# A decoder layer: the transfers of the row maxima issued by ScalarE instead of SyncE

**Profiler page.** One profiled execution on the slowest core, in us unless ns is written; L12 is line 12 of the kernel. 1 busy time (PEld: TensorE's weight loads), 2 busy tenths in 40 slices (PEclk: granted clock), 3 DMA queues, 4 the chain that ended last, 5 costly groups with the idle time before them and its releaser, 6 DMA issues. The chain is left out here.

```text
span 792.9 us, 14311 instructions
## 1 busy us (share of the span) xinstructions
PE 674.6 (85%) x5256; PEld 619.0 (78%) x5256; DVE 478.2 (60%) x1013; ACT 320.1 (40%) x704; POOL 231.7 (29%) x257
## 2 busy tenths in 40 slices
PE   6567988879957899988999899998888894989986
PEld 4455766767747799988999889998888884978876
DVE  4543556637633576775777766767667765555543
ACT  4133545436624344453344434543344333243331
POOL 7112424314422122212312212212232313142332
PEclk9888999989967999998999999998999996989898
DMA  7766264463004000000000000000000000000000
GB/s 251 226 170 203 80 214 126 138 170 95 15 6 155 0 2 1 14 14 0 0 0 13 13 0 0 0 0 1 1 1 1 2 1 1 28 1 28 0 26 28
DMA packets 25679, 40.11 MB, mean 51 GB/s; under 512 B 2336, under 2 KB 11424, under 8 KB 25632
## 3 DMA queue, kind: packets, MB, share of 16 engines
q1 hardware_dynamic: 25632, 39.49, 16.1%
HBM read 24.67 MB, written 14.68 MB: 50 GB/s over the span
## 5 line engine op out<-in xcount | busy, mean ns | idle before, releaser
L1059 DVE TENSOR_REDUCE neg_max<-bank 128x2 f32<-128x512 f32 (+1 forms) x96 | 65.4, 690 | 83.6 <-PE bank L1519 52.7
L376 PE MATMUL bank<-slots_hl,whhT_hl 128*128 128x256 f32 x864 | 113.6, 291 | 0.0
L1762 PE MATMUL bank<-attn_hl,vg_hl 128*128 128x256 f32 x864 | 110.7, 289 | 1.3 <-ACT attn_hl L687 1.2
L376 PEld LDWEIGHTS bank<-slots_hl,whhT_hl 128*128 128x128 f32 x864 | 108.8, 195 | 1.0
L1762 PEld LDWEIGHTS bank<-attn_hl,vg_hl 128*128 128x128 f32 x864 | 106.3, 196 | 1.8 <-ACT attn_hl L687 1.4
L723 ACT ACTIVATE pT<-bank 128x512 f32<-128x512 f32 x96 | 57.0, 597 | 71.4 <-PE bank L1532 54.6
L573 POOL TENSOR_SCALAR_AFFINE_SELECT pT<-pT 128x512 f32<-128x512 f32 x64 | 40.7, 638 | 117.2 <-ACT pT L723 117.2
L646 POOL TENSOR_TENSOR slots_hl<-slots,slots_hl 128x512 fp32r<-128x512 f32 x16 | 20.5, 1282 | 137.3 <-ACT slots_hl L687 137.3
L673 POOL TENSOR_TENSOR hid_hl<-hid,hid_hl 128x512 fp32r<-128x512 f32 x32 | 40.8, 1285 | 57.6 <-ACT hid_hl L687 57.6
L376 PE MATMUL bank<-x2T_hl,keys_hl 128*128 128x256 f32 x384 | 54.0, 298 | 0.0
L376 PEld LDWEIGHTS bank<-x2T_hl,keys_hl 128*128 128x128 f32 x384 | 51.3, 205 | 0.2
(11 more groups left out here) (185 smaller groups left out, 1398.3 us busy)
## 6 DMA issues: line engine op xcount, KB each, us to landing
q_rows<-q_hl SPq DMA_DIRECT2D x24, 256.0 KB
k_rows<-k_hl SPq DMA_DIRECT2D x24, 256.0 KB
q_op<-q_rows SPq DMA_DIRECT2D x32, 192.0 KB, 3.2
k_op<-k_rows SPq DMA_DIRECT2D x16, 384.0 KB, 5.1
xT_in<-in_xT_dram SPq DMA_DIRECT2D x4, 512.0 KB, 5.1
x_in<-in_x_dram SPq DMA_DIRECT2D x8, 256.0 KB, 5.9
c_in<-in_ctx_dram SPq DMA_DIRECT2D x8, 256.0 KB, 2.6
out_dram<-y_out SPq DMA_DIRECT2D x8, 256.0 KB, 2.1
```

The costliest lines, as they stand in the source:

```text
L376: mm = pe.matmul(dst, left(a), right(b), start=first and n == 0, stop=last and n == 2, skip_group_check=True)
L1059: dve.tensor_reduce(dst, src, AX.X, ALU.max, negate=True).then_inc(max_ok, 1)
L1762: mm = pe.matmul(halves(b)[:, m, :], vg_hl[:, j, v_part, 3 * t + r, q:q + P], attn_hl[:, j, at_part, t, :], start=n == 2 and a + m + t == ...
```

**Old kernel.**

| what | value |
| --- | --- |
| median of 3 runs | 798.0 us (792.93 to 798.23) |
| profiled execution, time | 794.62 us |
| profiled execution, span | 792.9 us |
| TensorE (PE) busy | 674.6 us, 85% |
| VectorE (DVE) busy | 478.2 us, 60% |
| ScalarE (ACT) busy | 320.1 us, 40% |
| GpSimd (POOL) busy | 231.7 us, 29% |
| attention stage | from about 30 to about 222 us of the span |

**Computes.**

```python
qkv = x @ w_qkv + b_qkv
att = jnp.einsum('bhqd,bhkd->bhqk', q, k) * scale
att = jnp.where(causal, att, -jnp.inf)
att = jax.nn.softmax(att, axis=-1)
y = jnp.einsum('bhqk,bhkd->bhqd', att, v)
x = _layernorm(x + y @ w_proj + b_proj)
```

**Change tried.** ScalarE issues the two transfers itself, right behind its copy to negT and before its next work; SyncE no longer has them in its program.

```diff
@@ SyncE
-            def maxima(hh):
-
-                n, half = hh // 2, hh % 2
-                sp.wait_ge(neg_ok, hh + 1)
-                for e in range(2):
-                    sp.dma_start(f32(q_op[K_ROWS:K_ROWS + 1, n % 2, e, 4 * half:4 * half + 4, :]),
-                                 f32(negT[4 * e:4 * e + 4, hh % 2, :])).then_inc(neg_in[hh % 2], 16)
...
-                if quad % 2 == 0 and 0 <= quad // 2 + 1 < 2 * B:
-                    maxima(quad // 2 + 1)
@@ ScalarE
                 after(act, neg_in[hh % 2], 32 * (hh // 2))
                 copy(negT[:, hh % 2, :], bank[BESIDE_BANK["neg", hh, 0]][0:8, 0:T]).then_inc(neg_ok, 1)
 
+            def maxima_in(hh):
+
+                n, half = hh // 2, hh % 2
+                act.wait_ge(neg_ok, hh + 1)
+                for e in range(2):
+                    act.dma_start(f32(q_op[K_ROWS:K_ROWS + 1, n % 2, e, 4 * half:4 * half + 4, :]),
+                                  f32(negT[4 * e:4 * e + 4, hh % 2, :])).then_inc(neg_in[hh % 2], 16)
+
@@ ScalarE, the loop over quads and thirds
                     if place % 2 == 0 and third == 1 and 0 <= quad // 2 + 1 < 2 * B:
                         maxima_out(quad // 2 + 1)
+                        maxima_in(quad // 2 + 1)
                     if key == (0, 1) and 2 <= 2 * period + 2 < B:
                         keys_hi(2 * period + 2, BESIDE_BANK["k", 2 * period + 2, 0])
```

**Forecast.** TensorE was taken to set the pace in the attention stage (busy 35.04 of 40 us). From 798 us, 5.5 us for three k_op advances came off and 1.5 us for ScalarE's issues was added: 794 us, range 787 to 800.

**Outcome.** New time over old: 1.0136, so slower.

The changed kernel takes 806.9 us (median of 4 runs, 804.64 to 808.26) against 796.05 us for the kernel before (4 runs): a ratio of 1.0136, with a 95% interval of 1.0088 to 1.0185. It is slower by some 11 us, outside the forecast range of 787 to 800 us. (The median before was 798.0 us of 3 runs when the forecast was made; a fourth brought it to 796.05.) A second set of runs on another chip gave 1.0144 (1.0096 to 1.0192).

The account below looks back on a forecast made before the run.

Parts of the forecast that it names:

- The waits for the maxima: Attention stage, first three periods: maxima transfers start about 5 to 6.6 us earlier, so TensorE's three waits, 8.5 us, should go.
- The advance of k_op: Three periods: about 1.8 us less SyncE issuing ahead of the k_rows stores each, k_op sooner; 5.5 us taken as gain.
- the first step: Attention stage: earlier maxima transfers remove TensorE's three waits for them, 8.5 us, though not all of it was expected to survive.
- ScalarE's issuing: Between ScalarE's copy and next exponential: sixteen issue pairs, about 1.2 us each; four places could cost 4.8 us, 1.5 charged.
- The strongest case against the forecast: ScalarE: slow issues delay k_hl copies and k_rows stores, no gap swallows 19.2 us; near 809 us; over 1% slower 0.06.

**Why the prediction was wrong.**

The forecast was 794 us, a gain of 4 on 798.0; the kernel took 806.9 us against 796.05, some 11 us more. The main cause is that TensorE now came out of its waits for k_op at half clock, in front of work whose time it sets itself: 6.1 of the 9.0 us by which the attention stage grew.

**The waits for the maxima.** The prediction said that transfers issued 5 to 6.6 us sooner would end TensorE's three waits for the maxima, 8.5 us. That happened: they were issued 5.1 to 6.9 us sooner, counted from the first store of q_rows, and no such wait is left.

**The advance of k_op: the step that failed.** It said that taking about 1.8 us of issuing from SyncE in each period brings k_op as much sooner, 5.5 us in all. The k_rows stores did begin 1.5 to 2.5 us sooner in their periods, but in the period looked at closely issuing them took 1.3 us longer, and nothing came of it: from the first store of q_rows to the use of k_op the three periods took 76.3 us (75.5 in a second profile), against 75.2 before. The stores and loads between moved data at the same rate, whoever issued the small ones: in the 19 us behind the first store of the second period 213 GB/s before and 210 after. That the transfers set the time of k_op is read from this; no run changed their amount. The Trainium skill, page "DMA: Bandwidth & Descriptors", section "Issuing engines are not separate DMA queues", states that transfers from any engine run on the same DMA engines and interleave, and that issuing from several only saves time on the sequencer. The trace agrees: the maxima went through a queue of their own and k_op was not sooner.

So the gain of the first step was owed back in full at the next wait. TensorE's three waits for the maxima and three for k_op were 14.8 us together before; after, those for k_op alone were 18.5.

**What was not in the sum at all: the clock, the main cause.** Before, TensorE's idle time in a period was two pieces, such as 2.81 us for the maxima and 0.52 us for k_op 11 us later. Behind the first the granted clock fell to half for some us, too, but k_op was still to come, and since it came no sooner when this half clock was gone, the time lost there had only taken the place of waiting; by the use of k_op the clock was full again in two periods of three. After, the idle time was one piece of 7.56, 5.06 and 5.87 us in the three periods, and behind each TensorE went on at half clock: the four matmuls that follow took 1.12 us, in place of 0.66 in the first two periods, and the granted clock of the two stretches behind the first two waits was 0.90 and 0.87 where it had been 1.00. The same 771 matmuls behind the waits kept it busy for 92.0 us in place of 85.9. This is 6.1 of the 9.0 us by which the attention stage grew in the profiles; ahead of the uses of k_op TensorE was busy for 4.0 us less than before, which bought nothing. It was tested: with TensorE kept at other matmuls during these waits, the changed kernel went from 1.0144 to 1.0055 times the kernel before, and the three stretches behind from 97.1 to 90.8 us, against 89.5 before. Two limits stay: the first stretch came back only from 23.8 to 23.1 us (21.6 before), as its clock still fell 2 us behind the wait, and the third got a better clock than it had before the change (1.00 against 0.95). The Trainium skill, page "TensorE: Matmul & The Clock Gate", section "HAM oscillation — how this bites in real kernels", describes a kernel in which waits for a transfer between bursts of matmuls bring the clock down to half each time; this trace agrees, with the 1.12 us above.

One of the three periods before already had the pattern: its wait for k_op was 4.57 us, and its first matmuls behind it took 1.12 us. The row was among the waits that the prediction added up (13.8 us in four), but it was read as a sum, not one by one.

**ScalarE's issuing.** The prediction charged 1.5 us for ScalarE's time in issuing, with 19.2 us as the worst case. The issues took 23.7 us of ScalarE's queue in the changed kernel, and most of it delayed nothing. Sixteen such pairs of issues added to the kernel before, with everything else left in place, cost a ratio of 1.0024 (0.9992 to 1.0056), about 1.9 us and perhaps none. The traces show where: behind the last use of k_op TensorE was idle for 2.6 to 2.9 us in all six profiles in which ScalarE issues, and for 1.1 us in the four in which it does not, as an exponential starts behind the issues. That term fits, and so does its reason. The strongest case against the forecast had added the full 19.2 us to the kernel, and gave 809 us; that the time came near it, 806.9, is chance, for the loss came another way: with SyncE issuing the same maxima early and nothing on ScalarE the kernel was slower by 0.99% (0.66 to 1.32).

**A second cost, and what stays open.** The loads of the second half of the operands wait for TensorE's progress. Once it no longer stopped for the maxima they were issued 0.8 to 1.4 us behind the first half, and before 3.0 to 4.9 us behind; both halves then share the transfers. From the issue of its load to its use k_op took 20.6 us in sum over the three periods both before and after, so this does not show as a loss between the two kernels. Yet with the second half held until the first had landed, the changed kernel took 797.35 us, 1.0018 times the kernel before (0.9985 to 1.005), and TensorE had k_op 1.1 to 1.4 us sooner after its issue. With the 6.4 us that work during the waits gave back this would be more than the whole loss, so the two remedies meet in part of it. How the gain of the hold divides between shorter waits and better clock in the timed runs stays open, since its one trace shows less of it (3.3 us in the stage) than the times do, and a low clock behind its waits. The mean clock of its executions, 0.935, was close to the 0.936 of the kernel before, which speaks for a part by the clock.

**What to carry to other kernels.**

A wait taken away ahead of another wait that the transfers set is not a gain: follow the engine to its next wait, and ask what sets that one, the issuing or the data. The same half clock can cost nothing ahead of a wait that the transfers set and all of its time behind it, so read the granted clock and the first matmuls behind each wait before adding waits up; if a long wait can't be shortened, work that keeps TensorE busy through it can pay. And when an engine gets ahead, look for the transfers that its progress sets free, and for those that they then compete with.

**What the runs showed of the hardware.**

- The four matmuls behind a wait for k_op took 1.06 to 1.12 us, as at half clock, behind waits of 3.58, 3.73, 3.93, 3.96, 4.35 us and more, and 0.66 us, as at full, behind waits of 0.52 to 1.93, 3.20, 3.41 and 3.84 us. These first matmuls do not tell all: behind the waits of 1.93 and 3.84 us, and behind the 2.81 us for the maxima in the kernel before, the clock was still full at first and at 0.50 in the window that began 2 us later, while behind 3.20 and 3.41 us it stayed at 1.00. So the length of the wait alone did not decide.
- Matmuls of 128x512 in bf16 started 0.22 us apart at full clock, though the row of each is 0.38 us long.
- A pair of issues of 4 KB each on ScalarE took 1.19 to 1.22 us in the changed kernel where SyncE was quiet, and 2.03 to 2.28 us while SyncE was issuing the large stores of q_rows; over the six profiles with such issues the latter took 1.66 to 2.52 us.
